# A decoder layer with expert choice: the router of half 0 placed inside the last steps of cross-attention

**Trace summary.** How to read it: one execution, slowest core, us unless ns; L and a number is a source line. 1 busy time by engine, 2 the same in 40 slices (tenths; PEclk the granted TensorE clock), 3 DMA queues, 4 the chain that set the end, 5 groups by cost and what they waited for, 6 DMA issues and landing times.

```text
span 241.3 us, 4431 instructions
## 1 busy us (share of the span) xinstructions
PE 220.8 (92%) x1699; PEld 149.3 (62%) x1699; DVE 186.1 (77%) x363; ACT 126.9 (53%) x228; POOL 74.9 (31%) x72
## 2 busy tenths in 40 slices
PE   8999987999999998949899898999999999999980
PEld 2445975975546656727533435888877777777770
DVE  3469679988989999796789873748998888656463
ACT  2424914902246533333146966888867665775422
POOL 5002844880030000010217110346665554333002
PEclk9999999999999999997999979999999999999997
DMA  6980000000000000000000400030440403000003
GB/s 213 382 305 3 0 0 1 4 3 3 0 1 3 0 3 3 0 1 3 3 0 0 130 0 0 3 97 36 130 133 0 130 13 120 0 0 4 0 1 87
DMA packets 4325, 10.95 MB, mean 45 GB/s; under 512 B 328, under 2 KB 2640, under 8 KB 4176
## 3 DMA queue, kind: packets, MB, share of 16 engines
q1 hardware_dynamic: 4160, 10.47, 12.7%
q10 hardware_dynamic: 144, 0.20, 0.2%
HBM read 10.15 MB, written 0.52 MB: 44 GB/s over the span
## 4 chain that ended last, share of the span: by engine, by line
PE 65%; DVE 24%; issue 5%; ACT 3%; DMA 1%; POOLq 0%; POOL 0%; DVEq 0%
PE ps L577 9%; PE ps L579 9%; PE ps L578 9%; DVE oden L1115 4%; PE ps L230 4%; PE ps L608 4%; PE ps L344 3%; PE ps L628 3%; PE ps L459 3%; DVE smax L1139 3%; PE ps L369 2%; PE ps L429 2%; PE ps L468 2%; PE ps L264 2%; DVE scen L1143 1%
## 5 line engine op out<-in xcount | busy, mean ns | idle before, releaser
L732 POOL TENSOR_TENSOR wl<-ew,wh 128x768 fp32r<-128x768 f32 x16 | 30.0, 1880 | 42.8 <-ACT wh L886 42.8
L230 PE MATMUL ps<-zeros 128*128 128x512 bf16 x119 | 35.9, 415 | 2.1 <-DVE zeros L955 1.2
L1259 DVE TENSOR_TENSOR hid<-sg,ps 128x512 f32<-128x512 f32 x32 | 21.7, 685 | 18.5 <-ACT sg L917 12.4
L1262 DVE TENSOR_TENSOR hid_l<-hid,hid_h 128x512 fp32r<-128x512 f32 x32 | 27.2, 873 | 0.9
L577 PE MATMUL ps<-xh,wh 128*128 128x512 f32 x64 | 25.1, 393 | 0.3 <-ACT xl L892 0.3
L579 PE MATMUL ps<-xh,wl 128*128 128x512 f32 x64 | 25.0, 390 | 0.0
L578 PE MATMUL ps<-xl,wh 128*128 128x512 f32 x64 | 24.9, 389 | 0.0
L922 ACT ACTIVATE hid_h<-hid 128x512 fp32r<-128x512 f32 x32 | 20.1, 631 | 5.0 <-DVE hid L1259 5.0
L230 PEld LDWEIGHTS ps<-zeros 128*128 128x128 bf16 x119 | 11.4, 104 | 17.1 <-issue 9.4
L917 ACT ACTIVATE sg<-ps 128x512 f32<-128x512 f32 x32 | 18.9, 594 | 5.7 <-PE ps L579 5.6
L858 ACT ACTIVATE prob<-scen 128x512 f32<-128x512 f32 x16 | 10.1, 629 | 20.2 <-DVE scen L1143 20.2
(11 more groups left out here) (186 smaller groups left out, 481.4 us busy)
## 6 DMA issues: line engine op xcount, KB each, us to landing
ew<-in_ew SPq DMA_DIRECT2D x8, 768.0 KB, 4.4
wb<-in_wb SPq DMA_DIRECT2D x1, 1287.5 KB, 9.6
wa<-in_wa SPq DMA_DIRECT2D x1, 581.5 KB, 6.0
xT<-in_xT SPq DMA_DIRECT2D x2, 256.0 KB, 3.5
ctxT<-in_ctxT SPq DMA_DIRECT2D x1, 512.0 KB, 6.8
x_tm<-in_x SPq DMA_DIRECT2D x1, 512.0 KB, 9.4
out<-x SPq DMA_DIRECT2D x4, 128.0 KB, 1.9
w<-in_w ACTq DMA_DIRECT2D x1, 193.5 KB, 3.6
```

What stands on the lines that cost most here:

```text
L230: pe.matmul(ps[:, b, :], zeros[:, 0:P], zeros[:], start=True, stop=True)
L732: pool.tensor_tensor(wl[:, e % 3], ew[:, e % WRING], wh[:, e % 3].bitcast(F32), ALU.subtract).then_inc(s["wl_done"], 1)
L1259: dve.tensor_tensor(hid[:, f, :], sg[:, f, :], ps[:, 2 * f + 1, :], ALU.mult).then_inc(s["hid_done"], 1)
L1262: dve.tensor_tensor(hid_l[:, e % 2, f, :], hid[:, f, :], hid_h[:, e % 2, f, :].bitcast(F32), ALU.subtract).then_inc(s["hl_done"], 1)
```

**Starting point.**

| | before |
|---|---|
| median of three runs | 243.22 us (241.83 to 244.51) |
| the profiled execution | 243.07 us, its span 241.3 us |
| PE busy | 220.8 us (92%) |
| DVE busy | 186.1 us (77%) |
| ACT busy | 126.9 us (53%) |
| POOL busy | 74.9 us (31%) |
| chain that ended last | PE 65%, DVE 24%, issue 5%, ACT 3% |

**Reference program.**

```python
# x: (16, 64, 128) float32
x = layernorm(x + recurrent_attention(x))
x = layernorm(x + cross_attention(x, ctx, mask))      # x2 in the kernel
# mixture, experts choose tokens
router_logits = silu(x @ router_w1) @ router_w2       # (16, 64, 16)
expert_probs = softmax(router_logits.transpose(0, 2, 1), axis=-1)
...
expert_weights, token_indices = top_k(expert_probs, 32)
expert_weights = expert_weights / (expert_weights.sum(-1, keepdims=True) + 1e-9)
expert_inputs = vmap(lambda h, i: h[i])(hidden_states, token_indices)
gate = silu(einsum('becd,edf->becf', expert_inputs, w1))
value = einsum('becd,edf->becf', expert_inputs, w2)
expert_out = einsum('becf,efd->becd', gate * value, w3)
...
output = vmap(combine)(token_indices, weighted)       # scatter-add over the tokens
x = layernorm(x + output)
```

**Modification.** In the lists of TensorE, ScalarE and VectorE the calls for half 0's router stand earlier, inside the loop of cross-attention or between its last divides. Half 1's router is interleaved with the gathers of half 0. The column matmuls of half 0 stand before the index row of pair 4, expert 1's rounding on ScalarE stands behind the copies of pair 3, the PSUM banks of these stages are dealt anew, and `wh` and `wl` are allocated ahead of `x2h`, `x2l`, `pick`, `xh` and `xl`. GpSimd's list is the same.

```diff
-ROWS = [0, 1]
+ROWS = [1, 2]
-GBANK = [2, 3, 4, 5]
+GBANK = [3, 4, 5, 6]
-AFTER = [dict(proj=7, x2T=0, hr=7, lg=6), dict(proj=5, x2T=4, hr=5, lg=7)]
+AFTER = [dict(proj=7, x2T=7, hr=7, lg=0), dict(proj=7, x2T=7, hr=7, lg=7)]
...
 # TensorE, loop of cross-attention
-                if i == 12:
-                    project_outputs(0)
...
+                if i == 11:
+                    project_outputs(0)
+                if i == 14:
+                    turn_x2(0)
+                if i == 15:
+                    router_hidden(0)
                 if i == 17:
-                    turn_x2(0)
-                if i == 18:
-                    router_hidden(0)
-            stay_warm(3, 2)
+                    router_logits(0)
+            stay_warm(6, ROWS[0])
             project_outputs(1)
-            router_logits(0)
-            stay_warm(18, 2)
-            turn_x2(1)
-            stay_warm(3, 2)
-            router_hidden(1)
...
-            stay_warm(6, 2)
             row(0)
             row(1)
-            router_logits(1)
-            stay_warm(3, 2)
+            stay_warm(6, GBANK[0])
+            turn_x2(1)
+            stay_warm(3, GBANK[0])
+            router_hidden(1)
             gather(0)
             row(2)
+            router_logits(1)
             gather(1)
             row(3)
             gather(2)
             gather(3)
+            columns(0)
+            stay_warm(6, GBANK[0])
             row(4)
             row(5)
-            columns(0)
             gather(4)
...
 # ScalarE
+                if i == 14:
+                    copy_T(xTn, 0, AFTER[0]["x2T"], "x2T_mm", 1, "x2T_done")
+                if i == 15:
+                    router_tanh(0)
...
-            copy_T(xTn, 0, AFTER[0]["x2T"], "x2T_mm", 1, "x2T_done")
-            router_tanh(0)
             round_x2(0)
             router_exp(0)
             round_weights(0)
             copy_T(xTn, 1, AFTER[1]["x2T"], "x2T_mm", 2, "x2T_done")
-            round_weights(1)
             router_tanh(1)
+            gathered(0)
+            router_exp(1)
             round_x2(1)
-            router_exp(1)
             act.activation(ident_r[:], ident, ACT.Copy).then_inc(s["ident_done"], 1)
-            for q in range(NPAIR):
+            for q in range(1, NPAIR):
                 gathered(q)
                 if q == 3:
                     bring_table(ACT.Silu)
+                    round_weights(1)
...
 # VectorE
+                if i == 12:
+                    residual_x1(0)
                 if i == 13:
-                    residual_x1(0)
+                    normalise(1, 0, x2, "x2_done")
                 if i == 15:
-                    normalise(1, 0, x2, "x2_done")
+                    router_gate(0)
...
             divide(6)
-            divide(7)
-            router_gate(0)
-            residual_x1(1)
             router_max(0)
             router_softmax(0)
             best_eight(0, 0)
+            divide(7)
+            best_eight(0, 1)
+            best_eight(0, 2)
+            residual_x1(1)
+            best_eight(0, 3)
+            positions(0)
             normalise(1, 1, x2, "x2_done")
+            make_pick(0)
+            make_pick(1)
+            router_gate(1)
+            for step in (weight_sum, weight_sum_guard, weight_sum_inverse):
+                link(step(0))
+            normalised_weights(0)
+            make_pick(2)
+            router_max(1)
+            make_pick(3)
+            router_softmax(1)
+            best_eight(1, 0)
+            gathered(3)
             for k in range(1, CAP // 8):
-                best_eight(0, k)
-            positions(0)
-            router_gate(1)
-            make_pick(0)
...
+                best_eight(1, k)
             positions(1)
+            columns(0)
             make_pick(4)
-            gathered(3)
+            make_pick(5)
             for step in (weight_sum, weight_sum_guard, weight_sum_inverse):
                 link(step(1))
             normalised_weights(1)
-            for q in range(4, NPAIR):
+            gathered(4)
+            for q in range(5, NPAIR):
...
 # VectorE, expert 2
-                    for hf in range(2):
-                        columns(hf)
+                    columns(1)
```

More of the change, by code:

```diff
@@ L150, in decoder_kernel @@
         ident_r = sb("ident_r", [P, P], F32R)
+        wh = sb("wh", [P, 3, 3, DFF], F32R)
+        wl = sb("wl", [P, 3, 3, DFF], F32R)
         x2h = sb("x2h", [P, 2, HP, D], F32R)
@@ L155, in decoder_kernel @@
         xl = sb("xl", [P, E, B, CAP], F32R)
-        wh = sb("wh", [P, 3, 3, DFF], F32R)
-        wl = sb("wl", [P, 3, 3, DFF], F32R)
         def const(name):
@@ L569, in _ @@
             gather(7)
+            pe.wait_ge(s["pcol_done"], 1)
+            stay_warm(4, ROWS[0])
             stay_warm(4, ROWS[0])
@@ L851, in _, with router_tanh @@
             bring_table(ACT.Exp)
+            def router_tanh(hf):
+                act.wait_ge(s["hr_mm"], hf + 1)
+                act.activation(hr[:, hf, :], ps[:, AFTER[hf]["hr"], :], ACT.Tanh, scale=0.5).then_inc(s["th_done"], 1)
             N2 = 2 * NPAIR
@@ L865, in _ @@
                     act.activation(probT[:, (i - 1) % 2].rearrange("p c q -> p (c q)"), ps[:, 4 + (i - 1) % 2, :], ACT.Copy).then_inc(s["pT_done"], 1)
-            def router_tanh(hf):
-                act.wait_ge(s["hr_mm"], hf + 1)
-                act.activation(hr[:, hf, :], ps[:, AFTER[hf]["hr"], :], ACT.Tanh, scale=0.5).then_inc(s["th_done"], 1)
             def round_x2(hf):
@@ L1121, in residual_x1, with router_gate @@
                 residual(1, hf, AFTER[hf]["proj"], x1[:, hf])
+            def router_gate(hf):
+                dve.wait_ge(s["th_done"], hf + 1)
+                dve.scalar_tensor_tensor(hr[:, hf, :], hr[:, hf, :], 1.0, ps[:, AFTER[hf]["hr"], :], ALU.add, ALU.mult).then_inc(s["hr_done"], 1)
             def full_queries(hf):
@@ L1145, in _ @@
                     divide(i // 2 - 2)
+                if i == 12:
+                    residual_x1(0)
                 if i == 13:
-                    residual_x1(0)
+                    normalise(1, 0, x2, "x2_done")
                 if i == 15:
-                    normalise(1, 0, x2, "x2_done")
-            def router_gate(hf):
-                dve.wait_ge(s["th_done"], hf + 1)
-                dve.scalar_tensor_tensor(hr[:, hf, :], hr[:, hf, :], 1.0, ps[:, AFTER[hf]["hr"], :], ALU.add, ALU.mult).then_inc(s["hr_done"], 1)
+                    router_gate(0)
             def router_max(hf):
@@ L1214, in _ @@
             best_eight(0, 0)
-            normalise(1, 1, x2, "x2_done")
-            for k in range(1, CAP // 8):
-                best_eight(0, k)
-            positions(0)
-            router_gate(1)
-            make_pick(0)
[L1221 to L1233, removed]
+            divide(7)
[4 more added lines that the diff above has]
+            positions(0)
+            normalise(1, 1, x2, "x2_done")
+            make_pick(0)
[10 more added lines that the diff above has]
+            gathered(3)
+            for k in range(1, CAP // 8):
+                best_eight(1, k)
             positions(1)
+            columns(0)
             make_pick(4)
-            gathered(3)
+            make_pick(5)
             for step in (weight_sum, weight_sum_guard, weight_sum_inverse):
```

**Outcome.** Run time went up by 7.0%.

| | before | after |
|---|---|---|
| median | 243.86 us (10 runs, 241.83 to 247.74) | 260.21 us (10 runs, 259.38 to 262.16) |
| ratio to before, 95% interval | 1 | 1.0702 (1.0656 to 1.0748) |
| profiled execution, its span | 243.07 us, 241.3 us | 258.62 us, 256.8 us |
| granted TensorE clock, mean of the span | 0.98 | 0.956 |
| PE, DVE, ACT busy | 220.8, 186.1, 126.9 us | 222.6, 187.6, 126.9 us |

No engine has more work to speak of: ScalarE's busy time is the same to the tenth of a microsecond. The first expert matmul starts 15.5 us later and the span is 15.5 us longer, so all that the change costs in the profiled execution is spent before the experts, and the experts give nothing back.

What follows compares the result with a forecast made beforehand. The prediction took pair 4's index row, waiting for half 0's columns and GpSimd's weights, as the bound: 9.1 us late, the first expert some 8 us late, so 243.2 + 8 = 251 us, range 246.5 to 255.5.

Steps and rivals of the forecast that it cites:

- late chain: Before pair 4's index row: half 0's columns wait for GpSimd's weights, 144.4 us; the row comes at 146.7, 9.1 us late.
- the late rounding: ScalarE rounds expert 1 only behind pair 3's copies and the table load, done at 141.5 us; GpSimd's low part needs it.
- the rival that the top-k behind pair 3's VectorE copy set the time: Half 1's top-k behind that copy, near 138.5 us, holds pair 4's index row until about 142.5 us; no chance given.
- The prediction's own way to the other side: Gathers and expert 1's rounding begin several microseconds earlier, the filled gaps survive: 241 us; no separate chance given.
- the start of the gathers: After cross-attention: half 1's x2 near 127.5 us instead of 124.5, first gather near 130 us, as before.
- the 3 us allowed for it: Half 0's router inside late cross-attention: half 1's x2 near 127.5 us instead of 124.5; filled gaps at most 3.1 us.
- columns and fillers at full clock: TensorE ahead of pair 4's index row: columns 1.0 us and six filler matmuls 1.3 us, ending at 146.7 us.
- TensorE is full behind it and gives nothing back: From the first expert, some 8 us late, to the end: TensorE is full, so the whole delay stays.

**Why the prediction had the direction right and the size wrong.**

**Main cause.** The change made the index row of pair 4 wait for a chain that had nothing to do with it: ScalarE's copies of pair 3, the table load, expert 1's rounding, GpSimd's low part and weights, half 0's column matmuls, six fillers. TensorE stood idle for 6.64 us at its end and the row started at 153.60 us instead of 137.59. With the rounding alone put back early the kernel took 251.94 us instead of 260.21, and the first expert came 6.7 us sooner; with the columns also behind the rows and the top-k ahead of pair 3's copy, 249.92 us and 9.6 us less up to the first expert. With half 0's router also put back behind cross-attention, and half 1's transposes ahead of the first index rows, it took 245.48 us against 244.63 for the kernel before.

**Direction and late chain: right.** The prediction named this chain, link by link, and its strongest link, the late rounding. The experiments bear it out, and they refute the rival that the top-k behind pair 3's VectorE copy set the time: moving the top-k ahead alone gave 260.01 us. The prediction's own way to the other side, gathers that begin earlier than it placed them, did not come: they began later. In program order one late call holds back everything behind it; by the Trainium skill, page PSUM — Partial Sum Buffer, section Engine vs sequencer instructions, the queues of ScalarE, VectorE and GpSimd are strictly first in, first out. This case's trace agrees: with the top-k moved ahead, VectorE stood 6.54 us at its copy of the columns, and the picks behind that copy stood with it, though their indices had long been done.

**The step that failed first: the start of the gathers.** The prediction said that the first gather would start near 130 us, as before, with x2 of half 1 at 127.5 us. It started at 134.32 us, with x2 done at 129.10 us. That is 4.3 us, 1.6 of it up to x2 and 2.7 between x2 and the gather, and pair 3's VectorE copy came 4.2 us late as well: at 142.74 us instead of 138.5. Two things were left out or put too low.

- The early router holds up cross-attention by more than the 3 us allowed for it (x2 came 4.6 us later than the 124.51 us of before). In the in-order lists half 0's hidden layer stands ahead of the values of steps 12 and 13 on TensorE, and its gate ahead of the next divide on VectorE. VectorE waited 1.18 us for the tanh and 1.84 us for the values, while TensorE's granted clock was 0.51 from 109 to 115 us, against 0.75 before. The two matmuls of the hidden layer took 2.07 us, where half 1's pair took 1.13 us, at full clock.
- Between x2 and the first gather the prediction left 2.5 us, and it took 5.2. TensorE idled 3.78 us before the first index rows, then ran six fillers in 2.76 us at a granted clock of 0.50, and the transposes started at 131.16 us, 2.1 us after x2 was ready. Then came the transposed copy, the hidden layer and the gather.

TensorE's timeline of the kernel after:

```profile
109.73 2.07 PE L478 MATMUL ps<-xTn,wb 128*128 128x512 f32 x2 [1.43 <-ACT xTn L840]
...
128.13 0.67 PE L527 MATMUL ps<-didx,cb 128*128 128x512 bf16 x2 [3.78 <-DVE didx L1183]
128.60 2.76 PE L230 MATMUL ps<-zeros 128*128 128x512 bf16 x6
131.16 0.99 PE L378 MATMUL ps<-wb,x 128*128 128x128 f32 x4
...
132.84 1.13 PE L478 MATMUL ps<-xTn,wb 128*128 128x512 f32 x2
...
134.32 0.50 PE L544 MATMUL ps<-pick,x2h 64*128 64x512 f32 x2
```

**The second step that was mis-sized: columns and fillers at full clock.** The prediction took 1.0 us for half 0's column matmuls and 1.3 us for the six fillers behind them, 2.3 in all. From the release by GpSimd at 149.12 us to the row at 153.60 us it took 4.5 us, and TensorE, behind 6.64 us of idleness, had a granted clock of 0.50 there (of 2.4 GHz, so the lower level of 1.2). With the rounding put back early the wait was only 1.41 us and columns and fillers took 3.03 us instead of 4.33: the columns ran at full clock (1.20 us), and then the clock fell all the same, to 0.58 over the fillers (1.83 us). So most of the difference to the prediction's 2.3 us, but not all of it, goes with the long wait. Windows from the first column matmul to the row, in the kernel after; then the columns and the fillers in the kernel with the rounding early (the granted clock is the third figure from the right):

```profile
149.27:153.60 4.33, 4.33 (x19) 2.68 (x19) 0.23 (x1) 0.00 (x0) 0.00 (x0) 0.50 0.39 159
```

```profile
144.09:145.29 1.20, 1.13 (x12) 1.09 (x14) 1.06 (x7) 1.00 (x2) 0.00 (x0) 1.00 0.70 215
145.29:147.12 1.83, 1.82 (x5) 0.59 (x5) 1.47 (x6) 0.00 (x0) 0.00 (x0) 0.58 0.61 255
```

That an idle TensorE falls to half its clock is what the Trainium skill says, page TensorE: Matmul & The Clock Gate, Part 1: The HAM clock gate; the trace agrees here with 0.50 behind 6.64 us of idleness.

**The sum.** The prediction gave 251 us and the kernel took 260.21; it put the first expert near 156.3 us and it came at 163.73. Of the 7.4 us missing, 4.3 came in ahead of the gathers, 0.4 at GpSimd (its weights took 1.49 us, not 1.05), 2.2 in columns and fillers, and 0.5 between the row and the first expert, where the changed kernel runs eight fillers (1.90 us) and the kernel before four (1.04 us). "TensorE is full behind it and gives nothing back" held: 15.5 us at the first expert, 15.5 us at the end of the span. The medians differ by 16.4 us, somewhat more than the profiles. The profile of the kernel with the top-k moved ahead shows a possible way to that: half 0's projection, now ahead of the scores of step 12, took 3.50 us at a granted clock of 0.55 where it takes 1.97 at full clock, and VectorE waited 3.62 us for those scores instead of 2.10. The profile of the changed kernel doesn't have this.

**Where the 15.5 us went.** The three orders in the second half (late rounding, columns ahead of the rows, VectorE's copy of pair 3 ahead of the top-k): 9.6 us, 6.7 of them the rounding alone. The router inside cross-attention, with half 1's transposes behind the first index rows: 4.2 us. What is left of the change when these are put back, the allocation of the buffers and the gathers woven into half 1's router among it: 1.3 us. Ahead of half 0's indices: 0.3 us. They add up to the 15.5 us, each read from one profile; what lies inside the 4.2 and the 1.3 us wasn't separated further.

**What to carry to other kernels.**

When a call is moved in one engine's list, follow every semaphore that it raises to the other engines' lists and ask what stands behind the call that waits for it: here one 0.83 us rounding, moved behind a group of copies, cost 6.7 us through GpSimd and TensorE. Work put into the gaps of a loop must be ready when its turn comes, or it makes new gaps for the loop itself; here 3.1 us of gaps were filled and 3.0 us of new ones opened just ahead of them. And where the walk through the lists leaves TensorE idle for several microseconds, take the matmuls and fillers behind that gap at half clock: here the granted clock was 0.50 over the fillers that followed 3.78 us of idleness and over the columns and fillers that followed 6.64 us.

**What the runs showed of the hardware that was not expected.**

VectorE's product of two SBUF operands that makes the indices took 2.25 us instead of 0.69 when GpSimd's own two-operand product ran beside it. Timeline of the kernel after, VectorE and GpSimd:

```profile
145.98 2.25 DVE L1183 TENSOR_TENSOR didx<-topf,wb 128x512 bf16<-128x512 f32 x1
...
145.87 1.80 POOL L734 TENSOR_TENSOR wl<-ew,wh 128x768 fp32r<-128x768 f32 x1 [4.75 <-ACT wh L892]
147.63 1.49 POOL L740 TENSOR_TENSOR dwgt<-topw,wb 128x512 f32<-128x512 f32 x1
```

With the rounding early GpSimd was idle at that time, the product took 0.69 us and GpSimd's weights 1.05 us. With all three orders the two overlapped again and the product took 1.48 us. It fits the Trainium skill, page VectorE: DVE Perf Modes, section Two Vector instructions with no wait between them, by which VectorE reads the second of two SBUF tensor inputs through an interface that it shares with GpSimd. VectorE's top-k searches, which read one input, took 0.22 to 0.23 us each beside GpSimd's product in the kernel after (from 139.43 us), as they did alone. The second input isn't the whole of it, though: in the kernel before, the conversion of half 1's top-k indices, with one input, took 0.67 us instead of 0.18 beside GpSimd's `dwgt`, and the two ended together. Timeline of the kernel before:

```profile
135.72 1.05 POOL L738 TENSOR_TENSOR dwgt<-topw,wb 128x512 f32<-128x512 f32 x1 [2.95 <-DVE topw L1190]
136.14 0.67 DVE L1175 CAST topf<-topi 128x32 f32<-128x32 uint32 x1
```

In the changed kernel the longer product delayed no index row, as the indices were ready at 148.23 us and the weights only at 149.12. With the columns behind the rows the index row waited for that product, which took 2.23 us.
